# A graph network's mixer layer: three passes over the nodes against two, with the queries kept in DRAM between them

## The chip, the cores and the metric

The program runs on one core of a Trainium2 chip. The metric is the device time of one execution, in microseconds. Five engines work side by side, each with its own instruction queue: TensorE (PE, with its weight loads PEld), VectorE (DVE), ScalarE (ACT), GpSimd (POOL) and SyncE (SP). They meet only at semaphores.

## The reference, cut to what matters

The program computes one block of a graph network for 6250 nodes of 256 features: a graph attention over 206,250 edges sorted by target node, a mixer of four layers over the nodes, and an LSTM with 6250 steps over their sum. The change is in the mixer; the edges matter because their work is threaded into the mixer's steps.

```python
def _linear_attn(x, Wq, Wk, Wv, Wo, bo):
    q = softmax(split(x @ Wq) * scale, axis=-1)      # over the 32 features of a head
    k = softmax(split(x @ Wk) * scale, axis=-2)      # over all nodes
    v = split(x @ Wv)
    context = einsum('bhnd,bhne->bhde', k, v)        # needs every node
    out = einsum('bhnd,bhde->bhne', q, context)
    return merge(out) @ Wo + bo
for i in range(DEPTH):                               # 4 layers
    x = x + _linear_attn(_layernorm(x, ln1), ...)
    x = x + (gelu(_layernorm(x, ln2) @ W1 + b1) @ W2 + b2)   # 256 -> 1024 -> 256
```

The edge part is a softmax over the edges of a node and a weighted sum of their source rows: `scores = h_src @ a_s + h_tgt @ a_t`, then maximum, exponential, sum and `agg = segment_sum(h_src * attn_weights, tgt)`.

## The kernel before, in words

**The tiles.** The nodes lie in SBUF as `y`, 50 tiles of 125 rows; a step of the mixer takes two tiles, so a pass has NS = 25 steps. `steps` (L65) writes step 0, a loop over four steps a turn, and the last four steps, for every engine alike; the parity `b` picks one of two buffers. A layer has three passes with a barrier among PE, ACT, DVE and SP after each (`barrier`, L568):

- `pass_a`: normalise two tiles (`norm_dve` L597 makes `z`, `norm_pe` L605 transposes it, `norm_act` L613 evicts it as `ht`), then keys (PE L757) and values (PE L767), the running column maximum of the keys (`k_max`, DVE L982), their exponential (ACT L880), its transposes (PE L738), copied from PSUM by DVE (`ek_rows`, L977), and the context of the step before (PE L746, added up by DVE in `context`, L994).
- Between `pass_a` and `pass_b`: the context is divided by its sums and multiplied with Wo into `cxo` (PE L853 and L858, DVE L1088 and L1093).
- `pass_b`: normalise the same tiles again, queries (PE L801), softmax over heads (`q_max`, DVE L1027; exponential, ACT L902; `q_norm`, DVE L1037), transposes (PE L784, ACT L893), the product with `cxo` (`attend`, PE L792), residual and new row statistics of the step before (`resid_dve`, L620).
- `pass_c`: normalise with the second statistics, W1 (PE L836), Gelu (ACT L915), W2 for the step before (`down`, PE L823), residual and statistics (`resid_dve`), and the bias (`bias_dve`, L592).

Before `pass_a` and `pass_c` one square root and one reciprocal turn all 50 variances into `rs` (`rstd_act` L149, `rstd_dve` L154).

**The edges.** The edges lie as 125 rows of 1650 columns. A unit is a run of columns; one unit goes with each of the first 24 steps of a pass, and UNITS = (3, 5, 9) says how many columns it has in the three passes, 17 for a layer's step in all. POOL gathers a column with one indirect DMA of 125 rows (`edge_gather`, L418, issued at L426) and copies the indices of the next unit (L416) after its first gather. DVE finds the running maximum (`max_found` L431, which waits for the gathers; `max_parted`, `max_ready`), ACT weighs (`edge_weigh` L464: one exponential, then a copy with scale a column), DVE adds up along the row in the next step (`edge_sum` L476: two SCALAR_TENSOR_TENSOR a column, L495, all of whose operands lie in SBUF; from the fourth column on with nothing else between them), and SP stores the unit (`edge_store` L510). There are NSLOT = 4 slots `eb`; POOL starts a slot's next unit when the last store of that slot has landed (L421).

**What sets the order.** On each engine the order is written out by hand. DVE's order in `pass_a` after the first step is `ek_rows`, `norm_dve` of the next step, `k_max`, `edges`, `context` of the step before; in `pass_b` it is `q_norm` of the step before, `norm_dve`, `q_max`, `edges`, `resid_dve`; in `pass_c` it is `norm_dve`, `edges`, `resid_dve`, `bias_dve`. SP's queue holds the weights' loads, then one `edge_store` a step. POOL's queue holds only the gathers and the index copies.

Of the kernel before, what the change touches and what calls it, by code (L numbers as in the profile page):

```python
# [21 lines left out]
ds = bass.ds  # L22
# [23 lines left out]
UNITS = (3, 5, 9)  # L46
# [18 lines left out]
def steps(eng, step):  # L65

    step(0, 0, (0, 0, 0), first=True)  # L70
    with eng.Fori(0, NSTEP // NSLOT - 1) as i:
        for j in range(1, NSLOT + 1):
            s = i * NSLOT + j
            step(s, j % 2, (j % NSLOT, i + j // NSLOT, s))
    for s in range(NSTEP - NSLOT + 1, NS):
        step(s, s % 2, (s % NSLOT, s // NSLOT, s) if s < NSTEP else None, last=s == NS - 1)
# [12 lines left out]
def gps_kernel(nc, x, src, dst, gnn_w, gnn_b, mag_b, attn_w, wq, wk, wv, wo, bo, g1, b1n, w1, b1, w2, b2,  # L89
               g2, b2n, wih, whh, bih, bhh, wlin, blin, fwa, bwa, ident, diag, node_id, tail_pos, out):  # L90
    node_tab = nc.dram_tensor("node_tab", (N, HW), F32).ap()
    edge_tab = nc.dram_tensor("edge_tab", (E, EW), F32).ap()
    xp_tab = nc.dram_tensor("xp_tab", (NT, 128, R * GT), F32).ap()
# [13 lines left out]
    with top:  # L107
        def sem(name):
            return top.enter_context(nc.semaphore(name))
# [57 lines left out]
        with ExitStack() as mid:  # L167
# [229 lines left out]
            with ExitStack() as ctx:  # L397
# [149 lines left out]
                qs, qe, qn, qt = sb(ctx, "qs", [R, 2 * D]), sb(ctx, "qe", [R, 2 * D]), sb(ctx, "qn", [R, 2, D]), carve(KC, SR)  # L547
# [8 lines left out]
                p_q, p_qt = p6[0:2], p6[2]  # L556
                m_z, m_zf, m_pt, m_ht = sem("m_z"), sem("m_zf"), sem("m_pt"), sem("m_ht")
                m_k, m_mx, m_ek, m_et, m_ekr, m_v, m_vs, m_cx = (sem(f"m_{n}") for n in ("k", "mx", "ek", "et", "ekr", "v", "vs", "cx"))
                m_q, m_qs, m_qe, m_qn, m_pqt, m_qt, m_o = (sem(f"m_{n}") for n in ("q", "qs", "qe", "qn", "pqt", "qt", "o"))
                m_f, m_g, m_res = [sem(f"m_f{r}") for r in range(4)], [sem(f"m_g{r}") for r in range(4)], sem("m_res")  # L560
                m_c1, m_c2, m_c3, m_c4 = (sem(f"m_c{n}") for n in range(1, 5))
                m_w, m_wd, m_one = sem("m_w"), sem("m_wd"), sem("m_one")
# [41 lines left out]

                def norm_pe(pe):  # L605
# [14 lines left out]
                def resid_dve(dve, own, s, free=None):  # L620
# [3 lines left out]
                    if own.count:  # L624
                        dve.wait_ge(s_dve, own.count)
                    added, told = [], []
                    for j in range(2):
                        a = dve.tensor_tensor(tile_of(y, s * 2 + j), tile_of(y, s * 2 + j), p_o[0:R, j * D:(j + 1) * D], ALU.add)
                        a.then_inc(s_dve, 1)
                        added.append(own.one())  # L630
                    for j in range(2):
                        dve.wait_ge(s_dve, added[j])
                        dve.bn_stats(bst[:, j, :], tile_of(y, s * 2 + j)).then_inc(s_dve, 1)
                        told.append(own.one())
                    for j in range(2):
                        dve.wait_ge(s_dve, told[j])
                        a = dve.bn_aggr(agg[:, j, :], bst[:, j, :])
                        if j == 0 and free is not None:
                            a.then_inc(free, 1)
                    a.then_inc(s_dve, 1)  # L640
                    at = own.one()
                    dve.wait_ge(s_dve, at)
# [6 lines left out]
                def _(sp):  # L649
# [34 lines left out]

                    first = begin(attention_loads(0) + [(blk[:], diag)])
# [3 lines left out]
                    for layer in range(DEPTH):  # L689
                        barrier("sp", sp)  # L690
                        coming = begin(forward_loads(layer))
                        units(sp, layer, 0, lambda place: edge_store(sp, place))
                        barrier("sp", sp)
                        units(sp, layer, 1, lambda place: edge_store(sp, place))
                        landed(coming)
                        barrier("sp", sp)
                        coming = begin(attention_loads(layer + 1)) if layer + 1 < DEPTH else 0
                        units(sp, layer, 2, lambda place: edge_store(sp, place))
                        if coming:
                            landed(coming)  # L700
                        barrier("sp", sp)
# [29 lines left out]
                def _(pe):  # L731
                    def pass_a(s, b, unit, first=False, last=False):
# [7 lines left out]

                        def context(vb):
# [6 lines left out]
                            m.then_inc(m_cx, 1)  # L748
                        if first:
                            norm_pe(pe)  # L750
                        else:
                            turn_ek()
# [12 lines left out]
                        for j in range(2):  # L765
                            for k in range(KC):
                                m = pe.matmul(p_v[0:R, j * D:(j + 1) * D], ht[:, b, k, j * R:(j + 1) * R], wab[:, 2, k, :],  # L767
                                              start=(k == 0), stop=(k == KC - 1))
                        m.then_inc(m_v, 1)
                        if not first:  # L770
                            context(1 - b)
                        if last:
                            turn_ek()
                            pe.wait_ge(m_vs, 1)
# [3 lines left out]
                    def pass_b(s, b, unit, first=False, last=False):  # L778
                        def turn_q():
                            pe.wait_ge(m_qn, 1)  # L780
                            pe.sem_inc(m_qn, -1)
                            for j in range(2):
                                for k in range(KC):
                                    t = pe.transpose(p_qt[:, k * SR + j * R:k * SR + (j + 1) * R], qn[:, j, k * 128:(k + 1) * 128], idn[0:R, 0:R])  # L784
                            t.then_inc(m_pqt, 1)

                        def attend():
                            pe.wait_ge(m_qt, 1)
                            pe.sem_inc(m_qt, -1)
                            for j in range(2):  # L790
                                for k in range(KC):
                                    m = pe.matmul(p_o[0:R, j * D:(j + 1) * D], qt[:, k, j * R:(j + 1) * R], cxo[:, k, :],  # L792
                                                  start=(k == 0), stop=(k == KC - 1))
                            m.then_inc(m_o, 1)
                        if first:
                            norm_pe(pe)
                        pe.wait_ge(m_ht, 1)
                        pe.sem_inc(m_ht, -1)
                        for j in range(2):
                            for k in range(KC):  # L800
                                m = pe.matmul(p_q[b][0:R, j * D:(j + 1) * D], ht[:, b, k, j * R:(j + 1) * R], wab[:, 0, k, :],  # L801
                                              start=(k == 0), stop=(k == KC - 1))
                        m.then_inc(m_q, 1)
                        if not first:
                            turn_q()
                        if not last:
                            norm_pe(pe)
                        if not first:
                            attend()
                        if last:  # L810
                            turn_q()
                            attend()

                    def pass_c(s, b, unit, first=False, last=False):
# [11 lines left out]
                        if first:  # L826
                            norm_pe(pe)
                        pe.wait_ge(m_ht, 1)
# [10 lines left out]
                        if not last:  # L839
                            norm_pe(pe)  # L840
                        if not first:
# [4 lines left out]
                    with pe.Fori(0, DEPTH):  # L846
# [14 lines left out]
                        steps(pe, pass_b)  # L861
                        barrier("pe", pe)
                        steps(pe, pass_c)
                        barrier("pe", pe)

                @block.scalar
                def _(act):
# [3 lines left out]
                    def pass_a(s, b, unit, first=False, last=False):  # L871
                        if first:
                            norm_act(act, b, 0)
                        if not last:
                            norm_act(act, 1 - b, 0)
# [6 lines left out]
                        a.then_inc(m_ek, 1)  # L882
                        act.wait_ge(m_v, 1)
# [4 lines left out]

                    def pass_b(s, b, unit, first=False, last=False):
                        def turned():  # L890
                            act.wait_ge(m_pqt, 1)
                            act.sem_inc(m_pqt, -1)
                            act.activation(flat(qt[:]), p_qt[:, 0:KC * SR], ACT.Copy).then_inc(m_qt, 1)  # L893
                        if first:
                            norm_act(act, b, 0)
                        else:
                            turned()
                        if not last:
# [896 lines left out]
```

## Time and profile before

| what | value |
|---|---|
| time, median of 3 runs | 14,411.36 us (14,410.8 to 14,421.09) |
| span of the profiled execution (the only time noted for it) | 14,425.7 us |
| PE, DVE, ACT, POOL busy over the span | 88%, 47%, 47%, 20% |
| the mixer's four layers | 301.5 to 3509.0 us of the span |
| POOL busy, slices 1 to 10 of 40 | 5 to 7 tenths each |
| after the mixer | edge tails and LSTM, to the end of the span |

One slice of the page's forty is 361 us; the mixer runs from the end of slice 1 into slice 10, and POOL is idle after that. A row of a timeline gives the start, the length, the engine and line, the operation, and in brackets the idle time before it with what ended it; several alike that follow one another are merged into one row with their count. All times are microseconds from the span's start unless marked ns.

### The profile page before, as it was taken

Reading aid. Unit: us, or ns where it says so; the run is one execution under the profiler, and the core shown is the slowest. Engines: PE = TensorE matmul, PEld = TensorE weight load, DVE = VectorE, ACT = ScalarE, POOL = GpSimd, SP = SyncE. Lnnn points to the kernel's source line nnn. Section 1 sums busy time; section 2 is a strip of 40 time slices with the busy share of each in tenths; the row PEclk is TensorE's granted clock in tenths of the full one; section 3 lists DMA queues with packets and bytes.
Section 4 is the critical chain, followed back from the end, with each engine's and each line's share of the span. In section 5 each row is a group of like instructions: output and inputs, shape, how many; then the busy total and the mean of one; then the engine's idle time right before and its main releaser. Section 6 shows DMA issues by size and latency. Waiting matters only on the chain. (4 is left out here: it accounts for less than half of the span.)

```text
span 14425.7 us, 1970254 instructions
## 1 busy us (share of the span) xinstructions
PE 12650.9 (88%) x904808; PEld 11223.3 (78%) x904808; DVE 6842.5 (47%) x48363; ACT 6802.9 (47%) x42405; POOL 2877.4 (20%) x4598
## 2 busy tenths in 40 slices
PE   3697878878699999999999999999999999999998
PEld 2585766756588888888888888888888888888886
DVE  5868677775533333333333333333333333333335
ACT  2474655655144444444444444444444444444443
POOL 5675757667000000000000000000000000000000
PEclk7898998988899999999999999999999999999998
DMA  4454545545200000000000000000000000000000
GB/s 91 128 152 120 148 128 143 136 129 145 94 3 3 2 2 2 3 2 2 2 3 2 2 3 2 2 3 3 2 2 2 3 2 2 3 2 2 3 2 20
DMA packets 692140, 542.16 MB, mean 38 GB/s; under 512 B 545207, under 2 KB 595929, under 8 KB 679740
## 3 DMA queue, kind: packets, MB, share of 16 engines
q1 hardware_dynamic: 469456, 315.98, 8.8%
q0 software_dynamic: 221600, 223.50, 6.6%
q10 hardware_dynamic: 934, 0.99, 0.0%
q8 instruction: 57, 0.93, 0.0%
q14 instruction: 93, 0.76, 0.0%
HBM read 286.02 MB, written 252.14 MB: 37 GB/s over the span
## 5 line engine op out<-in xcount | busy, mean ns | idle before, releaser
L1510 PE MATMUL p_g<-ring,wh 128*32 128x16 f32 x800000 | 8099.8, 185 | 663.2 <-DVE ring L1613 401.0
L1510 PEld LDWEIGHTS p_g<-ring,wh 128*32 128x32 f32 x800000 | 7487.6, 109 | 1438.2 <-DVE ring L1613 1134.2
L1551 ACT ACTIVATE cell<-p_g 128x3 f32<-128x3 f32 x12500 | 2180.9, 174 | 5594.6 <-PE p_g L1510 5594.6
L1606 DVE CUSTOM_DVE_ANT_1 cj<-cell 128x4 f32<-128x4 f32 x12500 | 2038.6, 163 | 5732.3 <-ACT cell L1551 5732.3
L1648 POOL COPY hist<-ring 128x6 f32 x2501 | 475.3, 190 | 10239.6 <-POOLq L1647 10239.6
L426 POOL DMA_INDIRECT eb<-node_tab,eidx x1650 | 2128.2, 1290 | 1013.6 <-POOLq L424 587.6
L1484 PE MATMUL p_g<-xq,idn 128*32 128x24 f32 (+3 forms) x80032 | 1614.8, 189 | 61.6 <-PEq L1497 15.3
L1484 PEld LDWEIGHTS p_g<-xq,idn 128*32 128x32 f32 x80032 | 1254.7, 110 | 231.6 <-issue 15.5
L1613 DVE SCALAR_TENSOR_TENSOR ring<-og,p_g 128x1 f32<-128x1 f32 x6250 | 969.1, 155 | 631.9 <-ACT p_g L1555 1.8
L1555 ACT ACTIVATE tc<-cell 128x1 f32<-128x1 f32 x6250 | 1219.9, 195 | 0.0
L1555 ACT ACTIVATE p_g<-cell 128x1 f32<-128x1 f32 x6250 | 1089.4, 174 | 0.0
L1559 ACT ACTIVATE og<-p_g 128x1 f32<-128x1 f32 x6250 | 1071.9, 171 | 2.1 <-PE p_g L1510 1.8
L1606 DVE DVE_READ_ACCUMULATOR2_ANT cell<- 128x1 f32 x12500 | 1030.2, 82 | 0.0
L1559 ACT ACTIVATE p_g<-p_g 128x1 f32<-128x1 f32 x6250 | 1020.8, 163 | 0.0
L1613 DVE SCALAR_TENSOR_TENSOR ring<-p_g,tc 128x1 f32<-128x1 f32 x6250 | 992.0, 159 | 0.1
L495 DVE SCALAR_TENSOR_TENSOR eb<-eb,exb 125x128 f32<-125x128 f32 x2720 | 788.8, 344 | 0.0
L823 PE MATMUL p_o<-x 128*125 128x256 f32 x3200 | 707.5, 379 | 7.2 <-PEq L820 7.2
L836 PE MATMUL p<-x 128*128 128x250 f32 x3200 | 701.0, 377 | 12.6 <-PEq L829 11.0
L473 ACT ACTIVATE eb<-eb,exb 125x256 f32<-125x256 f32 x1650 | 690.3, 497 | 35.8
L836 PEld LDWEIGHTS p<-x 128*128 128x128 f32 x3200 | 612.2, 192 | 86.8 <-issue 14.8
L823 PEld LDWEIGHTS p_o<-x 128*125 128x125 f32 x3200 | 592.8, 188 | 93.5 <-issue 8.7
L1491 PE MATMUL p_g<-wh 128*32 128x96 f32 x10000 | 501.2, 257 | 0.0
(224 smaller groups left out, 7731.8 us busy)
## 6 DMA issues: line engine op xcount, KB each, us to landing
edge_tab<-eb SPq DMA_DIRECT2D x98, 1019.8 KB
edge_tab<-eb SPq DMA_DIRECT2D x96, 566.6 KB
edge_tab<-eb SPq DMA_DIRECT2D x96, 339.9 KB
eb<-node_tab,eidx POOLq DMA_INDIRECT x1650
xp_tab<-xo SPq DMA_DIRECT2D x50, 500.0 KB, 2.6
xq<-xp_tab SPq DMA_DIRECT2D x1251, 8.0 KB, 1.7
xq<-xp_tab SPq DMA_DIRECT2D x1250, 12.0 KB, 1.7
edge_tab<-eb SPq DMA_DIRECT2D x98, 118.4 KB
```

Source lines behind the costliest of these rows:

```text
L426: pool.indirect_dma_start(eb[s][:, j, 0:HW], None, node_tab, bass.IndirectOffsetOnAxis(ap=eidx[u][:, j:j + 1], axis=0)).then_inc(e_got[s], 16)
L473: a = act.activation(eb[s][:, j, 0:D], eb[s][:, j, 0:D], ACT.Copy, scale=exb[:, s, n + j:n + j + 1])
L495: dve.scalar_tensor_tensor(eb[s][:, j, half[h]], before, exb[:, s, j:j + 1], eb[s][:, j, half[h]], ALU.mult, ALU.add).then_inc(s_dve, 1)
L823: m = pe.matmul(p_o[0:R, j * D:(j + 1) * D], gt[:, gb_, m_, j * R:(j + 1) * R], w2s[:, m_, :], start=(m_ == 0), stop=(m_ == FC - 1))
L836: m = pe.matmul(p6[r][:, h * SR:(h + 1) * SR], w1s[:, k, m_ * 128:(m_ + 1) * 128], ht[:, b, k, :], start=(k == 0), stop=(k == KC - 1))
L1484: m = pe.matmul(to[32 * q:32 * q + 32, :, :, 0:W // 4], idn[:, 32 * q:32 * q + 32], xq[h][:, :, c0:c1].unsqueeze(3).broadcast_to([128, HB[ ...
L1510: m = pe.matmul(to[32 * q:32 * q + 32], wh[:, k, D * q + 32 * c:D * q + 32 * c + 32], ring[:, (s - 1) % TS, k:k + 1].broadcast_to([128, w] ...
L1551: act.activation(cell[:, s, k, 0:6:2], gate_at(h, u, k)[:, :, 0], ACT.Tanh).then_inc(l_s[k], 1)
L1555: return act.activation(to, cell[:, (s + 1) % TS, k, 5:6], ACT.Tanh)
L1559: return act.activation(to, gate_at(h, u, 2 + k)[:, :, 0], ACT.Tanh)
L1606: dve.tensor_tensor_reduce(cj[:, k, :].rearrange("p (a b) -> p a b", a=2), cell[:, s, k, 0:4].rearrange("p (a b) -> p a b", a=2), cell[:, ...
L1613: dve.scalar_tensor_tensor(ring[:, s, k:k + 1], gate, 1.0, th, ALU.add, ALU.mult).then_inc(l_h[turn((s + 1) % TS)[0]][k], 1)
```

## The change

`pass_b` is gone. `pass_a` takes the queries from the same normalised tiles: PE's order in a step becomes transposes of the exponentials of the step before, keys, transposes of the normalised queries of the step before (`turn_q`), queries, `norm_pe`, values, context. DVE's order becomes `q_norm` of the step before, `k_max`, `norm_dve`, `q_max`, `edges`, `context`. `ek_rows` moves from DVE to ACT. The transposed queries go to DRAM (`q_tab`, 128 x 500 floats a step) through a part of the Gelu buffer, one `q_store` a step on SP ahead of that step's `edge_store`. In `pass_c` SP loads them three steps ahead (`q_load`), PE multiplies them with `cxo` into a bank of its own (`attend` for step s+2, between `norm_pe` and `down`), DVE adds the residual and takes the statistics (`attended`), ACT takes the square root of two variances in every step (`spread`), and DVE normalises with them (`norm2_dve`). `resid_dve` of the feed-forward part comes one step later and before the edges. The barriers after `pass_b` and after `pass_c` are gone. The edge units are 6 and 11 columns instead of 3, 5 and 9. For DVE four more steps of `pass_c` are written out ahead of its loop.

```diff
-UNITS = (3, 5, 9)
+UNITS = (6, 11)
...
-def steps(eng, step):
+def steps(eng, step, apart=0):
...
+                p_q, p_qt = ps(ctx, "p_q"), ps(ctx, "p_qt")
+                p_a = p_q
...
+                def spread(act):
+                    act.wait_ge(m_var, 1)
+                    act.sem_inc(m_var, -1)
+                    act.activation(sd2[:], agg2[:, :, 1], ACT.Sqrt, bias=small[0:R, 0:1]).then_inc(m_sd, 1)
...
+                def norm2_dve(dve, own, s):
+                    dve.wait_ge(m_sd, 1)
+                    dve.sem_inc(m_sd, -1)
+                    dve.reciprocal(rs2[:], sd2[:]).then_inc(s_dve, 1)
...
+                    for j in range(2):
+                        a = dve.tensor_scalar(z[:, j, :], tile_of(y, s * 2 + j), agg2[:, j, 0:1], rs2[:, j:j + 1], ALU.subtract, ALU.mult)
+                    a.then_inc(m_z, 1)
...
+                def attended(dve, own, s):
+                    dve.wait_ge(m_a, 1)
+                    dve.sem_inc(m_a, -1)
+                    added(dve, own, s, p_a, 1, m_qu)
+                    dve.nop().then_inc(m_var, 1)
...
+                    def q_store(n, b):
+                        sp.wait_ge(m_qt, 1)
+                        sp.sem_inc(m_qt, -1)
+                        sp.dma_start(q_rows(n), flat(gt[:, b, 0:KC, :])).then_inc(m_sf[b], 16)
...
+                    def q_load(n, b):
+                        sp.wait_ge(m_qu, 1)
+                        sp.sem_inc(m_qu, -1)
+                        sp.dma_start(flat(qt[b][:]), q_rows(n)).then_inc(m_ql[b], 16)
...
+                                q_store(i * NSLOT + j, j % 2)
+                                edge_store(sp, unit_place(layer, 0, (j, i, i * NSLOT + j)))
...
+                                q_load(i * NSLOT + (j + 3), (j + 3) % 2)
+                                edge_store(sp, unit_place(layer, 1, (j, i, i * NSLOT + j)))
...
+                        if not first:
+                            turn_q()
+                        rows(p_q, 0, m_q)
...
+                        if not (isinstance(s, int) and s + 2 >= NS):
+                            attend(b)
                         if not first:
                             down(1 - b)
...
+                        else:
+                            ek_rows()
+                            turned(1 - b)
...
+                        if not (isinstance(s, int) and s + 2 >= NS):
+                            spread(act)
...
+                            q_norm()
+                        k_max()
                         if not last:
                             norm_dve(dve, s + 1)
                         q_max()
-                        edges(1, s, unit)
+                        edges(0, s, unit)
...
+                    def pass_c(s, b, unit, first=False, last=False):
+                        if first:
+                            attended(dve, own, s)
+                            settled(dve, own)
+                            norm2_dve(dve, own, s)
+                            attended(dve, own, s + 1)
+                            settled(dve, own)
+                        if not (isinstance(s, int) and s < 2):
+                            resid_dve(dve, own, s - 2)
+                        bias_dve(dve, own, s, b2b)
+                        if not last:
+                            norm2_dve(dve, own, s + 1)
+                        edges(1, s, unit)
+                        if not (isinstance(s, int) and s + 2 >= NS):
+                            attended(dve, own, s + 2)
```

`added`, which `attended` and `resid_dve` share, holds the two additions, two row statistics and two aggregations that `resid_dve` held before.

## Rows read from the trace of the kernel before

**Rows 1.** Busy time by stretch: pass_a, pass_b, pass_c of the second layer.
```profile
core 0: us, PE busy (x) PEld busy (x) DVE busy (x) ACT busy (x) POOL busy (x), PEclk, DMA share, GB/s
1102.00:1269.50 167.50, 138.91 (x800) 119.34 (x800) 142.36 (x664) 100.14 (x297) 90.95 (x93) 0.96 0.47 123
1277.00:1532.50 255.50, 160.71 (x600) 121.60 (x600) 225.76 (x829) 109.98 (x246) 165.51 (x152) 0.82 0.48 126
1532.50:1904.20 371.70, 355.99 (x1700) 313.20 (x1700) 223.76 (x923) 260.21 (x541) 281.96 (x231) 0.98 0.57 152
```

**Rows 2.** Timeline of POOL in that pass_c: gathers (L426) and index copies (L416).
```profile
1566.56 1.21 POOL L426 DMA_INDIRECT eb<-node_tab,eidx  x1 [12.88 <-POOLq L424]
...
1571.45 2.06 POOL L426 DMA_INDIRECT eb<-node_tab,eidx  x1 [0.30 <-issue]
...
1575.33 1.22 POOL L426 DMA_INDIRECT eb<-node_tab,eidx  x1 [0.30 <-issue]
1576.85 1.22 POOL L426 DMA_INDIRECT eb<-node_tab,eidx  x1 [0.30 <-issue]
...
1854.78 0.21 POOL L416 COPY eidx<-srci 125x9 int32 x1
...
1868.05 1.21 POOL L426 DMA_INDIRECT eb<-node_tab,eidx  x1 [0.30 <-issue]
1869.27 0.20 POOL L416 COPY eidx<-srci 125x9 int32 x1
```

**Rows 3.** Timeline of DVE in the same pass, and the reciprocal that opens the next layer.
```profile
1559.44 0.29 DVE L508 COPY ecar<-eb 125x256 f32<-125x256 f32 x1
...
1569.72 2.70 DVE L495 SCALAR_TENSOR_TENSOR eb<-eb,exb 125x128 f32<-125x128 f32 x10
...
1904.21 0.47 DVE L158 RECIPROCAL rs<-sd 125x50 f32<-125x50 f32 x1 [6.62 <-DVEq L157]
```

**Rows 4.** Waits in the same pass: total us, times, longest.
```profile
DVE emax L437 <- DMA eb<-node_tab,eidx: 33.4, 10, 5.1
```

**Rows 5.** Timeline of PE in the same pass: W1 of two successive steps.
```profile
1562.55 6.94 PE L836 MATMUL p<-x 128*128 128x250 f32 x32
...
1576.66 6.92 PE L836 MATMUL p<-x 128*128 128x250 f32 x32
```

**Rows 6.** Timeline of DVE in pass_b, one step: softmax sums to residual.
```profile
1405.22 0.69 DVE L1041 TENSOR_REDUCE qsum<-qe 125x16 f32<-125x512 f32 x1 [0.72 <-DVEq L1039]
...
1406.23 0.69 DVE L1047 TENSOR_TENSOR qn<-qe,qrc 125x512 f32<-125x512 f32 x1
...
1407.55 0.68 DVE L1031 TENSOR_REDUCE qmx<-p 125x16 f32<-125x512 f32 x1
...
1408.87 0.22 DVE L484 TENSOR_TENSOR_SCAN eden<-exb,eden 125x5 f32<-125x5 f32 x1
...
1412.66 0.76 DVE L628 TENSOR_TENSOR y<-y,p_o 125x256 f32 x2
```

**Rows 7.** Timeline of PE in the same step of pass_b.
```profile
1407.07 0.62 PE L784 MATMUL p<-idn,qn 125*128 125x125 f32 x4 [3.31 <-DVE qn L1047]
...
1408.55 3.56 PE L792 MATMUL p_o<-x 128*125 128x256 f32 x8 [0.15 <-PEq L789]
1411.94 1.89 PE L801 MATMUL p<-x 128*125 128x256 f32 x8
```

**Rows 8.** Groups of instructions in that pass_b: line, operation, busy us, mean ns.
```profile
L792 PE MATMUL p_o<-x 128*125 128x256 f32 x200 | 74.8, 540 | 4.1 <-PEq L789 3.8
```

**Rows 9.** Timeline of DVE in pass_a of the third layer, one step.
```profile
1927.65 0.69 DVE L980 COPY ekr<-p 125x512 f32<-125x512 f32 x1 [0.26 <-DVEq L979]
...
1932.54 0.18 DVE L997 TENSOR_TENSOR zt_m<-za,kf 128x2 f32<-128x2 f32 x1
...
1933.56 0.69 DVE L980 COPY ekr<-p 125x512 f32<-125x512 f32 x1 [0.26 <-issue]
```

**Rows 10.** Timeline of ACT in pass_c: table load, then the copies of nine columns.
```profile
1613.67 1.28 ACT L469 ACT_TABLE_LOAD   x1
...
1615.31 3.70 ACT L473 ACTIVATE eb<-eb,exb 125x256 f32<-125x256 f32 x9
```

More of the change, by code:

```diff
@@ L618, in norm_act, with added @@
                                        scale=ln[:, 2 * which, k:k + 1]).then_inc(m_ht if k else m_zf, 1)
-                def resid_dve(dve, own, s, free=None):
+                def added(dve, own, s, frm, stat, free):
+                    if own.count:
+                        dve.wait_ge(s_dve, own.count)
+                    sums, told = [], []
+                    for j in range(2):
+                        dve.tensor_tensor(tile_of(y, s * 2 + j), tile_of(y, s * 2 + j), frm[0:R, j * D:(j + 1) * D], ALU.add).then_inc(s_dve, 1)
+                        sums.append(own.one())
+                    for j in range(2):
+                        dve.wait_ge(s_dve, sums[j])
+                        dve.bn_stats(bst[:, 2 * stat + j, :], tile_of(y, s * 2 + j)).then_inc(s_dve, 1)
+                        told.append(own.one())
+                    to = agg2 if stat else agg
+                    for j in range(2):
+                        dve.wait_ge(s_dve, told[j])
+                        a = dve.bn_aggr(to[:, j, :], bst[:, 2 * stat + j, :])
+                        if j == 0:
+                            a.then_inc(free, 1)
+                    a.then_inc(s_dve, 1)
+                    dve.wait_ge(s_dve, own.one())
@@ L622, in resid_dve @@
+                def attended(dve, own, s):
[3 more added lines that the diff above has]
+                    dve.nop().then_inc(m_var, 1)
+                def resid_dve(dve, own, s):
                     dve.wait_ge(m_o, 1)
                     dve.sem_inc(m_o, -1)
[L624 to L639, printed above, removed]
@@ L640, in resid_dve @@
-                    a.then_inc(s_dve, 1)
-                    at = own.one()
-                    dve.wait_ge(s_dve, at)
+                    added(dve, own, s, p_o, 0, m_res)
                     dve.tensor_copy(mv[:, ds(s * 2, 2), :], agg[:]).then_inc(s_dve, 1)
@@ L748, in context, with rows @@
                             m.then_inc(m_cx, 1)
+                        def rows(to, w, done):
+                            for j in range(2):
+                                for k in range(KC):
+                                    m = pe.matmul(to[0:R, j * D:(j + 1) * D], ht[:, b, k, j * R:(j + 1) * R], wab[:, w, k, :],
+                                                  start=(k == 0), stop=(k == KC - 1))
+                            m.then_inc(done, 1)
                         if first:
@@ L764, in pass_a @@
                             pe.sem_inc(m_vs, -1)
[L765 to L769, printed above, removed]
+                        rows(p_v, 2, m_v)
                         if not first:
@@ L776, in pass_a, with attend @@
                             context(b)
[L778 to L781, printed above, removed]
+                    def pass_c(s, b, unit, first=False, last=False):
+                        def attend(ab):
+                            pe.wait_ge(m_ql[ab], 16)
+                            pe.sem_inc(m_ql[ab], -16)
                             for j in range(2):
@@ L795, in pass_b @@
[L795 to L814, printed above, removed]
+                                    m = pe.matmul(p_a[0:R, j * D:(j + 1) * D], qt[ab][:, k, j * R:(j + 1) * R], cxo[:, k, :],
+                                                  start=(k == 0), stop=(k == KC - 1))
@@ L815, in down @@
+                            m.then_inc(m_a, 1)
                         def down(gb_):
@@ L1097, in _ @@
                         barrier("dve", dve)
-                        steps(dve, pass_b)
-                        rstd_dve(dve)
-                        barrier("dve", dve)
-                        steps(dve, pass_c)
-                        barrier("dve", dve)
+                        steps(dve, pass_c, 1)
             with ExitStack() as ctx:
```

171 lines of the change are left out of this document (82 added, 89 removed).

## The prediction

> **What bounds the kernel now.** I read the page first, then the busy times of the three passes, then the timelines of POOL, DVE and PE inside them. The change touches only the mixer, 3207.5 us of a span of 14,425.7; what follows it has the same code, so I hold it constant. The second layer takes 802.2 us, from 1102.0 to 1904.2 [rows 1], and four such layers fill the mixer's stretch. No single engine owns a layer. In pass_a PE (139 of 167.5 us) and DVE (142) are both close to full. In pass_b DVE is (226 of 255.5), while PE is busy 161 us at a mean granted clock of 0.82. In pass_c PE is (356 of 371.7) [rows 1]; its step repeats every 14.11 us [rows 5].
>
> The reader should see one more limit, which the busy times hide. POOL starts a gather every 1.52 us even when it waits for nothing: 1.22 us of work and 0.30 of issue. From the fifth unit of pass_c to the first of the next pass it needs 301.5 us for 20 units, 15.07 a unit, and the last one still takes 14.49 [rows 2]. That is more than PE's 14.11: POOL starts ahead and ends behind, and DVE waits 33.4 us in ten pieces for gathered rows [rows 4]. So pass_c already runs at the edge of the gathers, and the change gives it eleven columns instead of nine.
>
> **pass_b removed.** Its 255.5 us are all there is to gain [rows 1]. Of the work in it only one normalisation, the fixed operations of one edge unit and one stage's start are saved: queries, their softmax and transposes move to pass_a, the product and the residual to pass_c, and all 17 columns stay.
>
> **The new pass_a.** DVE's order now closes a loop through PE: softmax sums, transposes, query product, maximum, edges, context, and again. From the sums' start to PE's transposes pass 1.85 us (1405.22 to 1407.07 [rows 6, 7]); the transposes take 0.62, the product 1.89 at full clock [rows 7], and 0.15 goes to the hand-over, as between qn's end (1406.92) and the transposes: 4.5. From the maximum to the edges 1.32; five columns take 3.79 (1408.87 to 1412.66) [rows 6], a sixth two instructions of 0.27 [rows 3]: 4.33. Context and the step's end take 1.02 (1932.54 to 1933.56) [rows 9]. The sum is 11.15. Key maximum and normalisation run in the shadow of the query product: if that cover went, DVE's own work would still be inside it. The copy that goes to ACT leaves this loop, and ACT, 100 us of 167.5 [rows 1], has room for it, three more columns and the exponential. Behind PE's new wait for the normalised queries stand the query product, the next tiles' transposes and the values; only the product is waited for at once. Behind ACT's wait for PE's query transposes stand the key exponentials, which PE needs last in the step. Without the loop a step had 5.91 (1927.65 to 1933.56) [rows 9], so 167.5 - 24 x 5.91 = 25.7 are start and end.
>
> The unknown is the clock of the query product. PE works about 8.1 us of such a step (5.56 as before [rows 1], 2.5 added) and then stands idle some 3 us for DVE. In pass_b an idle of 3.31 us is followed by transposes at full clock and then a product of 3.56 us instead of about 1.9 [rows 7], the level of 1.2 GHz against 2.4; over the pass that product has 74.8 / 25 = 2.99 [rows 8]. There it stood beside DVE's work; here it stands in the loop. The bounds are 1.89 and 3.56; I take 3.15, between the mean and the row with the same idle, nearer the mean because the product now starts earlier after the idle. The step is 12.4, and the pass 25.7 + 24 x 12.4 = 323.
>
> **Between the passes** I keep 7.5 us [rows 1]. One barrier goes, but SP now waits there for the last query store and issues two loads. Bounds: 2 us less, 4 us more.
>
> **The new pass_c on PE.** Attention's product adds 1.89, so a step is 16.0 and 25 make 400. The old pass has 371.7 - 25 x 14.11 = 19 besides; the new start adds a product at half clock 3.6, residual and statistics (at most 255.5/25 - 7.44 = 2.8 [rows 1, 6]), a table load of 1.28 [rows 10] and a root: about 9. PE alone would give 428. ACT had 260.2 / 25 = 10.4 a step [rows 1]; two copies of 0.41 [rows 10], a third table load and a root make 12.9, under 16. DVE had 8.95; two columns 1.1, residual and statistics, and a small reciprocal make some 12.5. Behind the root's wait on ACT stands the next Gelu, which can't begin before W1's first quarter anyway.
>
> **The new pass_c on POOL.** Two gathers add 3.04. The edge sums add more: of the ten SCALAR_TENSOR_TENSOR that DVE runs without a gap from 1569.72 to 1572.42 [rows 3], the gather begun at 1571.45 took 2.06 instead of 1.22 and ended 1.09 after the run did [rows 2]: it was held until the run ended. Eleven columns make the run four instructions, 1.08 us, longer. From the last pace 14.49 + 3.04 + 1.08 = 18.6 a unit, from the mean 15.07 it is 19.2; I take 18.7, since DVE will wait for nearly every unit and the phase then settles as in the last ones. POOL can't run further ahead than four slots: the fifth unit's gathers begin when the first is stored, 34 us into the old pass (1566.56), now 13 later (the 9 above, a root ahead of the sums, and two columns more to copy, sum and store). From the last gather to the layer's end pass 36 us (1868.05 to 1904.21) [rows 2, 3]. So 47 + 20 x 18.7 + 36 = 457, above PE's 428: in this pass the gathers become the bound.
>
> By the Trainium skill, "SBUF — State Buffer", section "SBUF: two separate sides", a DVE instruction with two SBUF inputs keeps the port pair from a reading GpSimd instruction for the length of that one instruction. By that rule a hold would be 0.27 us, a unit 17.1 and the pass PE's 428; row 1571.45 shows three times as long a hold.
>
> **DMA and SP.** Each step stores, later loads, 128 x 500 floats, 256 KB. On SP the store stands ahead of the edge store, but the queries are turned early in a step and the edges end late, so it delays nothing. The load waits for `attended` two steps back and is needed a step later; if it comes late PE waits for it, but on a pass paced by POOL PE has 2.7 us to give. The rows show 123 to 152 GB/s [rows 1]; this adds 14 to 20. Bounds: nothing, or 1 us a step where it holds stores back; I take nothing. POOL's order only changes its lengths.
>
> **The sum.** 323.3 + 7.5 + 457 = 787.8 against 802.2: 14.4 us a layer, 58 in four. The sum is of differences inside the profiled execution, whose span is 0.1% above the median; taken from the median of 14,411.4 it gives 14,354.
>
> **The rivals.**
> *The clock stays up* (the query product at 1.89). For it: pass_a before had 0.96, and PE is busier than in pass_b. Against it: the idle of 3 us is pass_b's. The pass is 25.7 + 24 x 11.15 = 293, a layer 757.6, the time 14,233.
> *The gathers don't bind.* POOL keeps up, pass_c is PE's 428; a layer is 758.8, the time 14,238. For it: a hold might be short where DVE waits in another phase. Against: even with no hold at all eleven gathers take 16.7.
> *The clock falls in every step*, the product at 3.56: a step 12.8, pass_a 333, a layer 797.4, the time 14,392, no change. For it: the row at the same idle. Against: the mean of 2.99. By the Trainium skill, "TensorE: Matmul & The Clock Gate", section "HAM oscillation — how this bites in real kernels", an engine that waits in every iteration starts each one at the throttled level. The trace agrees only in part: product steps of pass_b average 2.99.
> *Slower: each unit holds two gathers.* Place: the run of fourteen in pass_c, 3.8 us, more than two gather times, beside more transfers. Two holds of 1.8 (the run less the 2.0 that a gather may start after it began) on 16.8 make 20.4 a unit, pass_c 491, a layer 821.8, the time 14,490. It decides from 19.8 a unit. For it: the mean pace of 15.07 already lies above the last. Against: the last pace is steady.
>
> **How the numbers follow.** A measurement of this kernel can tell about 0.2%, 29 us. Chances: the forecast 0.42 (its own range 14,300 to 14,400), clock up 0.15, gathers free 0.14, clock down in every step 0.14, two holds 0.15. Faster: three quarters of the forecast and the two fast cases, 0.61; same: the rest of the forecast and the clock case, 0.24; slower 0.15. The range leaves out the slow case and both fast ones together (14,116): from 14,200, one fast case with the other partly, to 14,435, which is 19.2 a unit and the slow product together.
>
> **What would show it.** Right: pass_a near 323 with a step of 12.4 and query products of about 3.1; POOL gathering without a pause through pass_c at 18.7 a unit, one gather a unit held for about 2 us beyond 1.22; DVE waiting in L437's successor for most units; PE with gaps of 2 to 3 us a step. Wrong: PE gapless in pass_c at 16.0 a step; pass_a under 300; POOL idle in pass_c after its first units; ACT's root or SP's loads ending PE's waits.

## The result, and the profile after

| what | before | after |
|---|---|---|
| median | 14,411.08 us (14,406.43 to 14,421.09, 4 runs) | 14,339.85 us (14,328.11 to 14,343.94, 4 runs) |
| span of the profiled execution | 14,425.7 us | 14,342.2 us |

The ratio is 0.9946, with a 95% interval of 0.9934 to 0.9958: faster by 71 us in the medians and by 83.5 in the profiled executions, where 58 had been forecast.

The first view is the busy time by stretch, for the two passes of the second layer and the two of the third. The columns are those of [rows 1], and the line numbers from here on are those of the kernel after.

```profile
1079.50:1385.30 305.80, 218.56 (x1100) 185.55 (x1100) 239.81 (x908) 172.32 (x444) 186.60 (x167) 0.89 0.55 151
1392.50:1853.30 460.80, 414.70 (x1900) 358.86 (x1898) 291.68 (x1194) 317.74 (x638) 369.15 (x284) 0.96 0.62 163
1853.30:2165.70 312.40, 228.35 (x1100) 193.02 (x1100) 239.75 (x908) 171.97 (x444) 189.85 (x173) 0.86 0.54 150
2173.00:2639.00 466.00, 418.24 (x1900) 361.43 (x1899) 292.40 (x1193) 317.27 (x638) 368.55 (x281) 0.95 0.61 160
```

These two layers take 773.8 and 785.7 us; from the first layer's start at 299.9 to the fourth's at 2639.0 it is 2339.1, or 779.7 a layer. The second layer before took 802.2. The two passes with the 7.3 us between them stand where 167.5, 255.5 and 371.7 stood [rows 1]. In the first pass no engine is full and PE's granted clock is low, 0.85 to 0.89 in all four layers. In the second POOL is busy four fifths of the time, 369 of 461 us, against 282 of 372 before.

In the first pass the sign to look for was the query product's length, by groups of instructions (busy us, mean ns of one):

```profile
L827 PE MATMUL p_q<-x 128*125 128x256 f32 x200 | 68.0, 502 | 0.0
L827 PE MATMUL p<-x 128*125 128x256 f32 x200 | 48.5, 386 | 0.0
```

The first line is the queries, 68.0 / 25 = 2.72 us a step; the second is the values, the same shape and count, a moment later in each step, at 1.94. Only the clock differs. In this pass 10 of the 25 query products take 1.89 us, the full clock, 6 take over 3.4, the half clock, and 9 lie between. PE's timeline and DVE's in two successive steps show how:

```profile
1202.73 0.69 DVE L1071 TENSOR_REDUCE qsum<-qe 125x16 f32<-125x512 f32 x1 [0.26 <-DVEq L1069]
1204.58 0.62 PE L812 MATMUL p_qt<-idn,qn 125*128 125x125 f32 x4 [3.46 <-PEq L809]
1205.03 1.89 PE L827 MATMUL p_q<-x 128*125 128x256 f32 x8
...
1213.73 0.69 DVE L1071 TENSOR_REDUCE qsum<-qe 125x16 f32<-125x512 f32 x1 [0.26 <-DVEq L1069]
1215.58 0.62 PE L812 MATMUL p_qt<-idn,qn 125*128 125x125 f32 x4 [3.47 <-PEq L809]
1216.03 3.44 PE L827 MATMUL p_q<-x 128*125 128x256 f32 x8
```

The first of these steps, with the product at full clock, takes 1213.73 - 1202.73 = 11.00 us; the forecast had added up 11.15 from rows of another pass. The second has the product near half clock throughout. Of the nine products at full clock that another step follows in this pass, eight are followed by a slower one.

In the second pass the timeline of POOL, and DVE's edge sum beside it, in one unit:

```profile
1630.70 0.21 POOL L419 COPY eidx<-srci 125x11 int32 x1
...
1634.14 1.35 POOL L429 DMA_INDIRECT eb<-node_tab,eidx  x1 [0.30 <-issue]
1635.79 4.12 POOL L429 DMA_INDIRECT eb<-node_tab,eidx  x1 [0.30 <-issue]
1640.22 1.21 POOL L429 DMA_INDIRECT eb<-node_tab,eidx  x1 [0.30 <-issue]
...
1635.07 3.76 DVE L498 SCALAR_TENSOR_TENSOR eb<-eb,exb 125x128 f32<-125x128 f32 x14
```

The run of fourteen lasts from 1635.07 to 1638.83. The gather begun at 1635.79 ends at 1639.91, 1.08 after the run, as the one before ended 1.09 after its shorter run [rows 2, 3]. It is 2.90 us longer than the usual 1.22, and no other gather of the unit takes over 1.35. Two more units of the pass, with a long and a short hold:

```profile
1523.26 4.13 POOL L429 DMA_INDIRECT eb<-node_tab,eidx  x1 [0.30 <-issue]
1522.54 3.75 DVE L498 SCALAR_TENSOR_TENSOR eb<-eb,exb 125x128 f32<-125x128 f32 x14
...
1655.69 2.85 POOL L429 DMA_INDIRECT eb<-node_tab,eidx  x1 [0.31 <-issue]
1653.69 3.76 DVE L498 SCALAR_TENSOR_TENSOR eb<-eb,exb 125x128 f32<-125x128 f32 x14
```

Here too the gather ends 1.1 us after the run. So it is in all 23 runs of the pass that hold a gather: whenever the gather began, it ends 1.08 or 1.09 us after the run's end. The held gathers take 1.80 to 4.13 us, 3.20 on the mean, which is 2.0 beyond 1.22. From the index copy at 1459.00 to that at 1688.11 are twelve units, 19.1 us each. The waits of the pass (total us, times, longest) show who pays:

```profile
DVE emax L440 <- DMA eb<-node_tab,eidx: 95.8, 18, 6.5
...
PE p_q L865 <- PEq L862: 32.5, 16, 3.3
```

DVE waits for gathered rows in 18 of 24 units, where it had ten waits and 33.4 us before [rows 4]. But PE's waits are put down to L862, the query load, and the forecast had named just that as a sign against itself. This had to be tried.

### The profile page after: what moved, and what is told of

Read it like the earlier page. It is cut to its first block and busy times, and to the rows that moved or that the text cites. A ratio compares the mean times of both kernels' runs of the same rounds, so it can differ in the third digit from the quotient of the medians.

```text
span 14342.2 us, 1966105 instructions
## 1 busy us (share of the span) xinstructions
PE 12588.7 (88%) x904408; PEld 11206.9 (78%) x904408; DVE 6604.9 (46%) x47099; ACT 6878.7 (48%) x42397; POOL 2946.0 (21%) x4502
## 5 line engine op out<-in xcount | busy, mean ns | idle before, releaser
L429 POOL DMA_INDIRECT eb<-node_tab,eidx x1650 | 2226.0, 1349 | 862.3 <-POOLq L427 426.5
L498 DVE SCALAR_TENSOR_TENSOR eb<-eb,exb 125x128 f32<-125x128 f32 x2912 | 824.6, 345 | 0.0
```

The costliest lines, as they stand in the source:

```text
L429: pool.indirect_dma_start(eb[s][:, j, 0:HW], None, node_tab, bass.IndirectOffsetOnAxis(ap=eidx[u][:, j:j + 1], axis=0)).then_inc(e_got[s], 16)
L498: dve.scalar_tensor_tensor(eb[s][:, j, half[h]], before, exb[:, s, j:j + 1], eb[s][:, j, half[h]], ALU.mult, ALU.add).then_inc(s_dve, 1)
```

## The experiments

The kernel before ran beside each: 14,406.78 us (14,402.39 to 14,410.22, 9 runs) beside 1, 3, 4 and 5, 14,419.94 us (14,408.97 to 14,427.12, 15 runs) beside 2, 6, 7 and 8, 14,411.24 us (14,401.38 to 14,417.83, 9 runs) beside 9. As the same kernel moved by up to 13 us between these groups, the ratios to it are surer than differences in us across them. Each edit is made to the kernel after unless it is said otherwise.

**1. The run broken.** A semaphore wait between the columns of the long edge sum; DVE computes the same. The loop already waited, at each instruction, for the one two places back, and ran without a gap. The new wait is for the instruction just before, ahead of the fifth column and each later one; it is from the fifth on, not the fourth as said of the kernel before, that nothing else stands between them.

```diff
                     for j in range(n):
+                        if n > 6 and j > at + 2:
+                            dve.wait_ge(s_dve, ran[1])
                         for h in range(2):
```

> In units of the second pass DVE waits for the column before at each column after the fourth, so that its run of 14 edge sums no longer goes without a gap; no work added or removed. Theory A (a gather that starts inside the gapless run is held until the run ends): the holds of 1.6 to 2.9 us vanish down to a few tenths, a unit falls from 18.7 to about 17.2 us, the second pass from 461 to about 432 (PE's bound), and the time by 25 to 29 us a layer, 100 to 115 in four: about 14,230. Theory B (the long gathers come from the transfers of the edge store, which starts at about the same time): the long gathers stay, and the time stays within 15 us of 14,340; DVE has the spare time for the added waits, about 1 us a step.

Measured: 14,200.45 us (14,199.25 to 14,204.06), 0.9857 [0.9842, 0.9873], 139 less than the kernel after. The second layer's two passes, and then POOL and DVE in one unit:

```profile
1044.00:1350.50 306.50, 220.16 (x1100) 186.67 (x1100) 240.19 (x908) 172.14 (x444) 181.48 (x163) 0.88 0.54 148
1358.00:1791.70 433.70, 405.09 (x1900) 353.15 (x1900) 307.02 (x1194) 318.40 (x638) 332.06 (x288) 0.98 0.67 175
```

```profile
1585.00 1.21 POOL L429 DMA_INDIRECT eb<-node_tab,eidx  x1 [0.30 <-issue]
1586.52 1.33 POOL L429 DMA_INDIRECT eb<-node_tab,eidx  x1 [0.30 <-issue]
1588.15 1.26 POOL L429 DMA_INDIRECT eb<-node_tab,eidx  x1 [0.30 <-issue]
...
1585.13 4.50 DVE L500 SCALAR_TENSOR_TENSOR eb<-eb,exb 125x128 f32<-125x128 f32 x14
```

The run is longer now, 4.50 us against 3.76, and still no gather beside it takes over 1.33; the longest of the pass is 1.72, where it was 4.13. A unit takes 17.1. The second pass falls by 27 us in this layer (31 and 34 in the first and third), and PE is busy 405 of 434 at a clock of 0.98. The gathers still bind a little: DVE waits 31.1 us in 14 pieces for gathered rows, as it did before the change [rows 4], and with ten columns experiments 8 and 9 have 414 to 419. The instructions, columns and bytes are the same as in the kernel after, and DVE is busier, so it is the run without a gap that held POOL. So the engines meet at more than the semaphores named at the start.

**2. The same in the kernel before.** The same wait in the nine-column sum of `pass_c`.

> The kernel before, with a semaphore wait between the columns of the nine-column edge sum of its last pass, nothing else changed. Theory A: at nine columns PE sets that pass (14.11 a step) and the gathers were only at its edge, so the hold of about 1 us cost nearly nothing there: the same time within 0.2%, 14,385 to 14,411, with DVE's waits for gathered rows (33.4 us in the pass) mostly gone. Theory B: the hold costs the kernel before too, by its waits of 33.4 us a layer: 14,310 or less; then the broken run would have been worth having without the change.

Measured: 14,415.99 us (14,411.82 to 14,422.78, 11 runs), 0.9998 [0.9989, 1.0007]. In the second layer's `pass_c` no wait of DVE for gathered rows is left, the longest gather is 1.59 us instead of 2.90, and the pass takes 372.2 us, from 1524.7 to 1896.8, against 371.7 [rows 1]. All but its first 0.3 us:

```profile
1525.00:1896.80 371.80, 355.90 (x1700) 313.15 (x1700) 234.60 (x923) 261.13 (x541) 261.45 (x231) 0.98 0.56 151
```

POOL is busy 261 us where it was 282. So the hold was there all along and cost nothing, because PE set that pass; two more columns let it surface. With the runs broken on both sides the change is worth 0.9998 - 0.9857, or 1.4%, some 200 us; the hold takes back 139 of them.

**3. PE's idle filled.** Four matmuls on operands at hand, into a bank that is free in this pass, before PE waits for the normalised queries.

```diff
                         if not first:
+                            for w in range(4):
+                                pe.matmul(p_o[0:R, 0:D], ht[:, b, 0, 0:R], wab[:, 2, 0, :], start=True, stop=True)
                             turn_q()
```

> Before PE waits for the normalised queries in the first pass it multiplies four times more, with a result that nobody reads (1.9 us of PE's idle 3.4). Nothing waits for it. Theory A (the query product runs at the half clock in many steps because PE stood idle before it, and it lies on the loop that paces the pass): the product falls from 2.72 us in the mean to about 1.9, a step from 12 to about 11.2, the pass from about 309 to 293 us, and the time by 13 to 20 us a layer, 50 to 80 in four: about 14,275. Theory B (the clock in this pass doesn't follow the idle time, or the product doesn't lie on the path): the time stays within 15 us of 14,340, or grows where the added products delay the transposes.

Measured: 14,251.15 us (14,240.81 to 14,259.8), 0.9892 [0.9877, 0.9907], 89 less than the kernel after. The second layer's first pass, and the query product in it:

```profile
1054.60:1340.00 285.40, 233.96 (x1292) 202.09 (x1292) 242.18 (x908) 173.57 (x444) 183.05 (x165) 0.98 0.59 160
```

```profile
L827 PE MATMUL p_q<-x 128*125 128x256 f32 x200 | 47.7, 381 | 0.0
```

PE does more and the pass is 20 us shorter: the product is at full clock in 24 of 25 steps, 47.7 / 25 = 1.91, and the clock of the pass is 0.98. In the other layers 20 to 23 of 25 are (2.13, 2.03 and 1.98 us on the mean); the four passes take 292.4, 285.4, 290.0 and 287.0, on the mean 21.7 less than in the kernel after. So the idle of 3.5 us in each step costs the clock, and the product at the lower clock stands in the loop through DVE.

**4. The query load one step earlier.** On SP each load stands a step ahead of where it was, before the edge store that it stood behind.

```diff
                         q_load(2, 0)
+                        q_load(3, 1)
...
-                                q_load(i * NSLOT + (j + 3), (j + 3) % 2)
+                                q_load(i * NSLOT + (j + 4), (j + 4) % 2)
...
```

> SP's queue in the second pass takes the load of the queries for the step after next but one ahead of the edge store instead of behind the store of the step before; nothing else. In the changed kernel PE waits 32.5 us a pass for this load. Theory A (the gathers pace the second pass, and PE's wait for the load only shows where the lateness lands): PE's wait for the load vanishes and comes back as a wait for the residual ahead of W2; the pass falls by 0 to 5 us, the time by 0 to 20: 14,320 to 14,340. Theory B (the place of the load in SP's queue paces the pass): the pass falls to about 428 us, the time by some 120 to about 14,220.

Measured: 14,333.57 us (14,316.89 to 14,336.61), 0.9948 [0.9935, 0.9962], no different from the kernel after. PE's waits in the second layer's second pass:

```profile
PE p_t L639 <- PEq L636: 38.4, 15, 4.9
PE p_q L866 <- PEq L863: 2.5, 1, 2.5
```

The wait for the load is gone, and 38.4 us of waiting stand at the next thing PE needs, the normalised tiles that DVE delivers late; the pass takes 461.3. The load had ended PE's waits without being their cause: on a pass that the gathers pace, PE is early for something.

**5. Units of seven and ten columns.** `UNITS = (7, 10)`: one column goes from the pass that the gathers bind to the other.

> Edge units of 7 and 10 columns instead of 6 and 11; nothing else. Theory A (the gathers pace the second pass, the loop through PE and DVE paces the first): a unit of the second pass loses one gather (1.52 us) and two instructions of the held run (0.54), so 18.7 becomes about 16.6 a unit, PE's 16.0 a step is nearly reached and the pass falls from 461 to about 430 us; the first pass gains one column in DVE's loop, 0.54 us a step, 24 steps, 13 us. Net about 17 us a layer, 70 in four: about 14,270. Theory B (the second pass is late because PE waits for the query load, whatever the gathers do): the second pass stays within 8 us of 461 and the kernel gets slower by the first pass's 13 us a layer: about 14,390.

Measured: 14,281.28 us (14,264.41 to 14,287.25), 0.991 [0.9895, 0.9925]. In the second layer the second pass falls to 427.7 us, as expected, but the first grows by 27 and not 13:

```profile
1070.30:1403.50 333.20, 236.87 (x1100) 199.82 (x1100) 252.48 (x956) 180.82 (x468) 222.24 (x193) 0.82 0.58 157
```

Its clock is 0.82 instead of 0.89. A column on DVE in the loop is also a longer idle of PE; the query product there has 78.4 / 25 = 3.14 us, 0.42 more than with six, which is 10 of the 14 us. The transposes ahead of it take 21.5 us in the pass, against 17.8, which is most of the rest.

**6. Broken and filled together** (edits 1 and 3).

> The run broken and PE's idle filled, both edits together. Theory A: the two act in different passes, the fillers in the first (285 us, as alone) and the broken run in the second (434, as alone), so a layer is 285 + 7 + 434 = 726 and the time is the sum of the two gains, 14,115 (14,095 to 14,135). Theory B: a shorter first pass leaves POOL with less lead and the second pass gives part of it back, as the filled kernel alone did (461 to 467): with 17.1 a unit the second pass would be 440 to 445, the time about 14,150.

Measured: 14,142.52 us (14,132.83 to 14,143.66), 0.9808 [0.9794, 0.9821]. In us it is between the two theories. But as ratios to the kernel before beside each, the two gains add up to 0.9857 + 0.9892 - 0.9946 = 0.9803, which lies inside the interval: the gains add up, as the first theory has it, and no loss is shown. The second pass is 432 us, as that theory had it. The first is 293 in the second layer, not 285; the query product there, and the wait ahead of it:

```profile
L829 PE MATMUL p_q<-x 128*125 128x256 f32 x200 | 53.7, 417 | 0.0
L814 PE MATMUL p_qt<-idn,qn 125*128 125x125 f32 x100 | 16.8, 294 | 46.7 <-PEq L811 46.7
```

That is 2.15 us a step against 1.91 with the fillers alone, at a nearly equal idle (46.2 us in the pass there). But it is one layer: over the four the product has 1.89, 2.15, 2.24 and 2.04 here and 2.13, 1.91, 2.03 and 1.98 in kernel 3, and the passes, 286.6, 293.0, 296.4 and 290.3, are 2.9 longer on the mean. The layers of one kernel differ by more than the two kernels do. Why some steps still lose the clock is open.

**7. All three** (edits 1, 3 and 4).

> Run broken, idle filled, and the query load one step earlier on SP. Theory A: with the gathers at 17.1 a unit the second pass is PE's, and so PE's waits for the load, 15 us in nine pieces there, are on the path now, unlike in the kernel with eleven held columns: the second pass falls by 8 to 15, the time by 30 to 60 below the kernel with the first two edits. Theory B: the lateness only moves to the normalised tiles, as it did when this edit was made alone: the same time within 10 us.

Measured: 14,122.16 us (14,114.08 to 14,127.31), 0.9794 [0.9781, 0.9807]: 20 less than the kernel without edit 4, and the two sets of runs don't overlap. Again between the theories. The waits for the load fall from 14.2 to 2.1 us in the second layer's second pass, and of that 11 come back as waits for the normalised tiles. The premise of the first theory, that the second pass is PE's here, holds only in part: DVE still waits 44.6 us for gathered rows in it, and experiment 8 shows a shorter one with ten columns. Still the earlier load, worth nothing where the held gathers paced, is worth 0.14% where they pace less. This kernel is the fastest of all that ran, 2.1% below the kernel before and 1.5% below the kernel after.

**8. and 9. All three with seven and ten columns.** In 8 the wait of edit 1 broke the seven-column run of the first pass too; 9 breaks only the longer one.

```diff
-                        if n > 6 and j > at + 2:
+                        if n > 7 and j > at + 2:
```

> The three edits with units of seven and ten columns in place of six and eleven. Theory A: the first pass has a loop through DVE, so its step grows by one column's two instructions, 0.54 us, 13 a pass, and with the idle filled the clock stays up (0.97 or more), so it is 13 and not the 27 that this split cost without fillers; the second pass, at 420 to 434 by then PE's own, gains less than 8. So it is 20 to 40 us slower than the kernel with six and eleven. Theory B: the gathers still set the second pass: ten of them take 15.5 a unit, the pass falls by 15 or more, and the kernel is as fast or faster.

Measured: 14,275.62 us (14,266.32 to 14,279.06), 0.9899 [0.9884, 0.9914]: 153 above kernel 7, where 20 to 40 were expected. The second theory is right about the second pass: it falls by 15, from 429 to 414, and DVE waits there for no gathered row, so eleven columns still cost something even in kernel 7. But the first pass is 342 us, 53 more. The edit was two in one, so it was taken apart:

> As the kernel with the three edits and units of seven and ten, but the seven-column run of the first pass left without waits between its columns; only the ten-column run is broken (in the kernel it is compared with, both were). Theory A: what made that kernel's first pass 342 us was the waits inside its seven-column run, four columns of which stand in the loop through DVE, and the idle of up to 6 us that this gave PE, with a clock of 0.87; without them the first pass is that of six columns plus 24 x 0.54 = 13, so 302 to 306 at a clock near 0.95, the second stays at 414 to 419, and the time is within 20 us of the kernel with six and eleven (14,105 to 14,145). Theory B: seven columns are too many for the loop whatever the run is like, as in the kernel with this split alone (333 us at a clock of 0.82): the first pass stays above 325, the time above 14,200.

Measured: 14,182.59 us (14,175.41 to 14,191.08), 0.9842 [0.9828, 0.9855]. The first passes of the two kernels in the second layer, 8 ahead of 9:

```profile
1059.40:1401.70 342.30, 270.31 (x1292) 229.31 (x1292) 259.19 (x956) 182.26 (x468) 209.96 (x188) 0.87 0.54 151
```

```profile
1043.10:1363.40 320.30, 260.95 (x1292) 222.05 (x1292) 252.21 (x956) 181.59 (x468) 212.46 (x185) 0.89 0.58 160
```

The wait that frees POOL costs 22 us where DVE's run stands in the loop. But 320 is also far above the 302 to 306 of the first theory: four fillers no longer hold the clock over the longer idle, and the query product takes 69.2 / 25 = 2.77 us. Six and eleven stay the better split of the two. More fillers were not tried.

## Why the prediction was right, and where its terms were off

The direction, the place of the gain and the new bound were right: one pass less, a first pass set by a loop through DVE and PE, a second set by the gathers and not by PE. The 14,339.85 us lie 14 below the forecast. Its terms were off in opposite directions, and that they partly cancel is luck.

- **The first pass** was put at 323 and took 309.8, 305.8, 312.4 and 313.5 in the four layers, 12.9 less on the mean than the 323.3 of the sum. The loop's sum held: the nine steps at full clock and with edges in the second layer take 11.07 on the mean, 11.15 forecast (its four terms add up to 11.17). Two terms were mis-sized. The query product was taken at 3.15 and has 2.77, 2.72, 2.90 and 2.92 in the four layers, 2.83 on the mean: 0.32 x 24 = 7.7. A step takes 12.1 with it, not 12.4. Start and end were taken from the old pass at 25.7; what the pass takes beyond 24 steps is 20.1 on the mean, 5.6 less. For the product I had left the mean of `pass_b`, 2.99, towards the row with the same idle; the mean was the better guide.
- **The second pass** was put at 457 and took 460.8 to 466.0. A unit takes 19.1 instead of 18.7, which is 8 us over 20 units; start and end are slightly shorter. The held gather was expected some 2 us longer than usual, one in a unit; that is what the trace has, 2.0 on the mean of 23. The missing 0.4 is in the pace without the hold, 17.1 in kernel 1, where the forecast had 16.7 for the gathers alone: 17.1 + 2.0 = 19.1. PE alone, put at 428, was too high: in kernels 8 and 9, where DVE waits for no gathered row in the second layer's pass, it has 414 to 419.
- **The gap** of 7.5 is 7.3. Summed over the mean layer, the terms are 310.4 + 7.3 + 463.6 = 781.3 against 787.8.
- **The DMA term**, taken at nothing, held where it was tried: moving the load changed nothing in experiment 4. POOL's waits for a free slot or an index in the second layer's second pass sum to 24 us, 16 of them one wait, so the stores held it back little.

**The rule of the SBUF page.** By the Trainium skill, "SBUF — State Buffer", section "SBUF: two separate sides", a DVE instruction with two SBUF inputs holds the port pair for its own length against a GpSimd instruction that reads SBUF. In the kernel after, the trace disagrees with a hold of 0.27 us, one instruction: a gather is held through a run of fourteen. In kernel 1, with a wait between the columns, it agrees: 1.72 at the longest is 0.50 beyond 1.22, about the two instructions of 0.27 that still follow one another. For this rival the forecast had a unit of 17.1 and a pass of 428; kernel 1 has 17.1 and 434. The runs show that DVE's gapless run holds the gather; that it does so by the port is the page's word, and no run here tests it.

**The rule of the clock page.** By the Trainium skill, "TensorE: Matmul & The Clock Gate", section "HAM oscillation — how this bites in real kernels", a kernel that waits for a DMA in every iteration starts each one throttled. The trace agrees only in part: 2.72 lies between 1.89 and 3.44, and the two steps shown above have the same idle of 3.46 and 3.47 ahead of a product at either level. With the idle filled, 20 to 24 of 25 were at the upper one.

**The rivals' prices** could be measured, since experiment 3 makes the one condition nearly true and experiment 1 takes the hold out of the other. "The clock stays up" was priced at 14,233; kernel 3 has 14,251. "The gathers don't bind" was priced at 14,238; kernel 1 has 14,200, since its first passes are those of the trace and not the forecast's 323, and its second is 434 and not 428. Both together were priced at 14,116; kernel 6 has 14,142 and kernel 7 14,122. The slower rival, two holds a unit, did not come about: at 19.1 a unit the pace is short of the 19.8 from which it would have decided.

**The sign that misled.** "SP's loads ending PE's waits" was listed as a sign against the forecast. It appeared, and the forecast's cause was still the right one. Which semaphore came last on an engine that is early does not by itself say what sets the pace; the pace of a unit does.

## What to carry to other kernels

When a change moves work into a pass that another engine's queue only just keeps up with, price the interference between the two engines at the new size: here a hold of about 1 us a unit that cost nothing at nine columns became 2 us at eleven and cost 139 us of the run, and a wait for the instruction just before, at each column, removed it. The same wait is a loss where DVE itself stands in the loop. In a loop that leaves TensorE idle, look for the product right behind the idle and compare it with the same shape later in the step; if it is longer, idle-filling matmuls can pay.

## What the runs showed of the hardware that was not expected

- A run of fourteen SCALAR_TENSOR_TENSOR on operands in SBUF, 3.76 us without a gap, held one indirect gather for 4.12 us; the same fourteen in 4.50 us, with waits between pairs, held none of their pass for more than 1.72. All 23 gathers held in a pass ended 1.08 or 1.09 us after their run, whenever they had begun.
- The clock behind an idle is not given by the length of that idle: 3.46 and 3.47 us came ahead of a product of 1.89 and of one of 3.44. With four fillers a step the product had 1.89 to 2.24 on the mean of a pass, differing between the layers of one kernel at nearly the same idle. What decides it was not found.
- One more column in the loop, 0.54 us of DVE, cost 27 us in 24 steps of the second layer, 10 of them by the clock of one product and nearly 4 by that of the transposes ahead of it.
